# Mamba mixer in a six-stage block: input weights loaded one pair further ahead, and the squares of the gated output on ScalarE instead of GpSimd

## The chip, the cores and the metric

One NeuronCore of one Trainium2 chip runs the whole program. The time is device microseconds of one launch. The kernel before takes 1072.07 us, the median of 3 runs (1071.22 to 1075.48). Times inside the program are microseconds from the first instruction of one profiled execution.

## The reference, cut to what matters

The program is a macaron of two layers over x of shape 2 x 512 x 256 (batch, tokens, features): FFN, attention, FFN, then FFN, a Mamba-2 mixer, FFN. Only the mixer is touched:

```python
zxbcdt = hidden_states @ W_in                 # (2, 512, 256) @ (256, 8512)
z, xbc, dt = ...                              # z: 4096, x: 4096, B and C: 128 each, dt: 64 heads
xbc = silu(causal_conv1d(xbc, conv_w, conv_b))  # four taps
y = ssd(x, softplus(dt + dt_bias), A, B, C, chunk=128) + D * x
yg = y * silu(z)
rms = rsqrt(mean(yg * yg, axis=-1) + 1e-5)    # over all 4096 inner channels of a token
out = (yg * rms * norm_w) @ W_out             # back to 256 features
```

The kernel applies `rms` after the product with `W_out`, so it needs the sum of the squares of `yg` over the channels of every token, and accumulates it beside the rest.

## The kernel before, in words

The 4096 inner channels are 32 units of 128 channels (two heads each), channels on the partitions and the 512 tokens of one batch on the free axis. The two batches are worked through one after the other, 64 units in all. A **turn** g takes two units: its *front* brings units A = 2g and B = 2g+1 as far as the turned x, its *back* finishes the pair a_, b_ of the turn before. So there are 33 turns: turn 0 has a front only, turn 32 a back only, and turn 17 (called opening) also closes batch 0. `turns` (L1006) writes this order out; steady turns are in hardware loops, those at the ends of a batch are written out one by one.

Each engine runs its own order of the same turn and waits on semaphores by count (`t.at(n)`: the count that is reached once unit 2g+n has been through that step).

- **PE** (`mix_tensor`): x projection of A (L1270), then the differences of A's first head (L1289, L1290: a matmul of small tables `DM` and `DS` that gives the exponents), inter-chunk product of a_ (L1306), differences of A's second head (which waits until ACT has read the first from the one PSUM bank), intra-chunk of a_ (L1316), z projection of A, differences of B, x projection of B, inter and intra of b_, output product of a_ (L1325), turning of A's x (L1297), z projection of B, turning of B's x, output product of b_.
- **ACT** (`mix_scalar`): last tap of A (L1400), exponentials of the differences (L1406), `decays` of a_ and b_ (L1411, from the `CSE` buffers), `scale_out` (L1418), `keep_high` (L1392: the high part of a unit's weights out of the load buffer `WZX`), last tap of B, exponentials of B, a one-column Silu that brings the other activation table (L1457), `silu_x` (L1425), `silu_z` (L1430), `keep_turned` (L1436), `scale_out` of b_, `keep_high(B + 2)` ahead of `silu_z(B)` and `keep_turned(B)`, and a one-column Exp that brings the table back (L1470).
- **DVE** (`mix_vector`): three taps of A (L1555), skip, decay and sum of a_ (L1591, L1584, L1597), weights (L1563), `gate(a_)` (L1605, which writes `YG`), three taps of B, the same for b_, `gate(b_)`, then `weigh(A)`, `weigh(B)` (L1574, three instructions each) and the last weights.
- **POOL** (`mix_pool`): `keep_low(A + 2)` (L1499: low part of the weights), `add_squares` of a_ and b_ (L1517 squares `YG` into `YQ`, L1519 adds it to `YA`), `keep_low(B + 2)`.
- **SP** (`mix_sync`): issues all loads from one queue, in this order: weights of unit 2g+2 (`next_zx(0)`, L1033, 256 KB), the two `CSE` loads for turn g+1 (L1076, two rows of DRAM each, broadcast to 64 partitions per row), weights of unit 2g+3 (`next_zx(1)`), after a wait for the last differences of the turn the three small loads of `DM` and `DS` (L1038, L1039), and the two `w_out` loads (L1081), the second of which waits for `scale_out(b_)`.

The unit's weights have two load buffers, one for A units and one for B units; each is free once `keep_low` has read it (`m_wl`).

Of the kernel before, what the change touches and what calls it, by code (L numbers as in the profile page):

```python
# [18 lines left out]
ALU = mybir.AluOpType  # L19
ACT = mybir.ActivationFunctionType  # L20
# [3 lines left out]
BATCH, SEQ, DIM = 2, 512, 256  # L24
# [50 lines left out]
class Chain:  # L75
# [5 lines left out]
    def step(self, ins):  # L81
        ins.then_inc(self.sem, 1)
        self.n += 1
        return self.n
# [5 lines left out]
def macaron(nc, a, stages=6):  # L90
    ctx = ExitStack()
    with ctx:
# [5 lines left out]
        def sem(name):  # L98
            if name not in sems:
                sems[name] = ctx.enter_context(nc.semaphore(name))  # L100
            return sems[name]
# [135 lines left out]
        T1 = ma.take(2, 3 * P)  # L237
        YY = ma.take(2, SEQ)
        YG = ma.take(2, SEQ)
        YQ = ma.take(SEQ)  # L240
        YA = ma.take(2, SEQ)
        WOS = ma.take(2, DIM)
        loads_at = ma.at
# [696 lines left out]
        def att_sync(sp):  # L940
# [24 lines left out]

        MIX_CREDITS = {
            "tensor": ["m_x", "m_z", "m_xt", "m_pi", "m_py", "m_out"],
            "scalar": ["m_cv", "m_xs", "m_sz", "m_e", "m_wos", "m_wh", "m_xk"],
            "vector": ["m_c1", "m_c2", "m_conv", "m_t1", "m_t2", "m_t3", "m_yg", "m_xw"],
            "pool": ["m_sq", "m_ya", "m_wl"],  # L970
            "sync": [],
        }
        HEAD_CREDITS = {"tensor": ["m_d"], "scalar": ["m_ex"], "vector": ["m_mm"]}
# [32 lines left out]
        def turns(eng, step, close):  # L1006

            step(Turn(eng, 0), 0, None)
            with eng.Fori(0, PAIR - 2) as k:
                step(Turn(eng, k + 1), 0, 0)  # L1010
            step(Turn(eng, PAIR - 1), 0, 0)
            step(Turn(eng, PAIR), 1, 0)
            step(Turn(eng, PAIR + 1), 1, 1, opening=True)
            with eng.Fori(0, PAIR - 3) as k:
                step(Turn(eng, k + (PAIR + 2)), 1, 1)
            step(Turn(eng, LAST), 1, 1, more=False)
            step(Turn(eng, LAST + 1), None, 1, more=False)
            close(1)
# [4 lines left out]
        def mix_sync(sp):  # L1023
            sp.dma_start(BCW, a["w_bc"]).then_inc(sem("mp_loaded"), 16)
            sp.dma_start(DTW, a["w_dt"]).then_inc(sem("mp_loaded"), 16)
            sp.dma_start(DTB, a["dt_bias"].unsqueeze(0).broadcast_to([P, SH])).then_inc(sem("mp_loaded"), 16)
            sp.dma_start(AB, a["A"].unsqueeze(0).broadcast_to([P, SH])).then_inc(sem("mp_loaded"), 16)
            sp.dma_start(CVP, a["conv"]).then_inc(sem("mp_loaded"), 16)
            sp.dma_start(DP, a["D"]).then_inc(sem("mp_loaded"), 16)
            sp.dma_start(NP_, a["norm"]).then_inc(sem("mp_loaded"), 16)  # L1030

            def load_zx(par, tile):
                sp.dma_start(WZX[:, par, :, :],  # L1033
                             a["w_zx"][ds(tile, 1), :, :, :].squeeze(0)).then_inc(sem(f"zx_loaded{par}"), 16)

            def load_differences(b, tile):
                for h in range(2):
                    sp.dma_start(DM[8:10, :, h, :].bitcast(fp32), csm[b, :, ds(tile, 2), h, :]).then_inc(sem("dm_loaded"), 16)  # L1038
                sp.dma_start(DS[0:8, :, :, :].rearrange("p u h j -> p (u h j)").bitcast(fp32),  # L1039
                             csn[b, :, ds(tile, 2), :, :].rearrange("r t h j -> r (t h j)")).then_inc(sem("dm_loaded"), 16)  # L1040

            for par in range(2):
                load_zx(par, par)
            sp.wait_ge(sem("cst_ready"), 1)
            sp.dma_start(csd, pCST[0:SH, :]).then_inc(sem("csd_stored"), 16)
            for s, (part, ready) in enumerate(((CSH, "cs_hi"), (CSL, "cs_lo"))):
                sp.wait_ge(sem(ready), 2)
                for b in range(BATCH):
                    sp.dma_start(csm[b, s, :, :, :].rearrange("t h i -> (t h) i"),
                                 part[:, b * SEQ:(b + 1) * SEQ].bitcast(fp32)).then_inc(sem("csm_stored"), 16)  # L1050
            for s, (part, ready) in enumerate(((CJH, "cj_hi"), (CJL, "cj_lo"))):
                sp.wait_ge(sem(ready), 2)
                for b in range(BATCH):
                    sp.dma_start(csn[b, s * CHUNKS:(s + 1) * CHUNKS, :, :, :].rearrange("c t h j -> (t h) c j"),
                                 part[:, b * SEQ:(b + 1) * SEQ].bitcast(fp32).rearrange("p (c j) -> p c j", c=CHUNKS)
                                 ).then_inc(sem("csm_stored"), 16)
            sp.wait_ge(sem("dm_made"), 1)
            sp.wait_ge(sem("csm_stored"), 16 * 8)
            sp.wait_ge(sem("csd_stored"), 16)
            load_differences(0, 0)  # L1060

            def step(t, front, back, more=True, opening=False):
                if front is None:
                    return
                b = front

                def next_zx(par):
                    sp.wait_ge(sem("m_wl"), t.at(par))
                    if isinstance(t.g, int):
                        load_zx(par, (2 * t.g + 2 + par) % UNITS)  # L1070
                    else:
                        load_zx(par, t.tile(b, 2 + par))

                def load_cse(par):
                    sp.wait_ge(sem("m_e"), t.at(par - 2))
                    sp.dma_start(CSE[:, par, :], csd[ds(t.value(4, 2 * par - 2 * b * UNITS), 2), b * SEQ:(b + 1) * SEQ]  # L1076
                                 .unsqueeze(1).broadcast_to([2, SP, SEQ])).then_inc(sem(f"cse_loaded{par}"), 16)

                def load_wo(par):
                    sp.wait_ge(sem("m_wos"), t.at(par - 2))  # L1080
                    sp.dma_start(WO[:, par, :],  # L1081
                                 a["w_out"][ds(t.tile(b, par), 1), :, :].squeeze(0)).then_inc(sem(f"wo_loaded{par}"), 16)

                if more:
                    next_zx(0)
                load_cse(0)
                load_cse(1)
                if more:
                    next_zx(1)
                    sp.wait_ge(sem("m_d"), t.head(B, 1))  # L1090
                    if isinstance(t.g, int):
                        after = t.g + 1
                        load_differences(after // PAIR, 2 * (after % PAIR))
                    else:
                        load_differences(b, t.tile(b, 2))
                load_wo(0)
                load_wo(1)

            turns(sp, step, lambda b: None)
# [279 lines left out]
        def mix_scalar(act):  # L1379
# [7 lines left out]
            def step(t, front, back, more=True, opening=False):  # L1387
# [15 lines left out]
                def exponentials(u, h):  # L1403
                    act.wait_ge(sem("m_d"), t.head(u, h))
                    act.wait_ge(sem("m_mm"), t.head(u - 2, 1))
                    act.activation(EX[:, u, h, :], ps[:, BD_, :], ACT.Exp).then_inc(sem("m_ex"), 1)  # L1406
# [25 lines left out]
                def keep_turned(u):  # L1432
# [2 lines left out]
                    act.wait_ge(sem("m_py"), t.at(u - 2))  # L1435
                    act.activation(XTK[:, u, :], ps[:, BXT, :], ACT.Copy).then_inc(sem("m_xk"), 1)  # L1436

                fr, bk = front is not None, back is not None
                if fr:
                    last_tap(A)  # L1440
# [12 lines left out]
                if fr:  # L1453
                    last_tap(B)
                    exponentials(B, 1)
                if fr:
                    act.activation(warm[:, 0:1], ones[:, 0:1], ACT.Silu)  # L1457
                    silu_x(A)
                    silu_z(A)
                    silu_x(B)  # L1460
                    keep_turned(A)
# [4 lines left out]
                if fr:  # L1466
                    silu_z(B)
                    keep_turned(B)
                if fr:
                    act.activation(warm[:, 1:2], ones[:, 0:1], ACT.Exp)  # L1470

# [2 lines left out]
        def mix_pool(pool):  # L1474
# [37 lines left out]

            def step(t, front, back, more=True, opening=False):
                def add_squares(u):
                    pool.wait_ge(sem("m_yg"), t.at(u))
                    pool.wait_ge(sem("m_ya"), t.at(u - 1))
                    pool.tensor_tensor(YQ, YG[:, u % 2, :], YG[:, u % 2, :], ALU.mult).then_inc(sem("m_sq"), 1)  # L1517
                    pool.wait_ge(sem("m_sq"), t.at(u))
                    pool.tensor_tensor(YA[:, back, :], YA[:, back, :], YQ, ALU.add).then_inc(sem("m_ya"), 1)  # L1519

                if opening:
                    close(0)
                if more:
                    keep_low(t, A + 2)
                if back is not None:
                    add_squares(a_)
                    add_squares(b_)
                if more:
                    keep_low(t, B + 2)
# [341 lines left out]
```

## Time and profile before

| | |
|---|---|
| runs | 1072.07 us median (1071.22, 1072.07, 1075.48) |
| profiled execution, its own time | 1067.16 us |
| its span | 1065.3 us |
| mean granted TensorE clock | 0.909 of full speed over the span |
| PE busy | 874.2 us (82%) |
| DVE busy | 797.3 us (75%) |
| ACT busy | 570.1 us (54%) |
| POOL busy | 416.9 us (39%) |
| the mixer's turns | from about 392 to 982 us of the span |

"Busy" is the time with an instruction in the engine, a share of the span. PE's matmuls overlap and their ends are modelled, so how much PE has to do is read from the starts of its instructions, and not from the busy share. A releaser behind an arrow is what ended a wait. Idle time of an engine costs only where another engine waits for its next result.

### The profile page before, as it was taken

Reading aid. Unit: us, or ns where it says so; the run is one execution under the profiler, and the core shown is the slowest. Engines: PE = TensorE matmul, PEld = TensorE weight load, DVE = VectorE, ACT = ScalarE, POOL = GpSimd, SP = SyncE. Lnnn points to the kernel's source line nnn. Section 1 sums busy time; section 2 is a strip of 40 time slices with the busy share of each in tenths; the row PEclk is TensorE's granted clock in tenths of the full one; section 3 lists DMA queues with packets and bytes.
Section 4 is the critical chain, followed back from the end, with each engine's and each line's share of the span. In section 5 each row is a group of like instructions: output and inputs, shape, how many; then the busy total and the mean of one; then the engine's idle time right before and its main releaser. Section 6 shows DMA issues by size and latency. Waiting matters only on the chain. (4 is left out here: it accounts for less than half of the span.)

```text
span 1065.3 us, 18312 instructions
## 1 busy us (share of the span) xinstructions
PE 874.2 (82%) x5344; PEld 702.2 (66%) x5344; DVE 797.3 (75%) x1292; ACT 570.1 (54%) x974; POOL 416.9 (39%) x356
## 2 busy tenths in 40 slices
PE   4836677786795568999989999999999999998695
PEld 3733467675684346777767777777777777777484
DVE  4994442489655648898989888888988889888654
ACT  2512222143553437666676666767666666766273
POOL 2443332034465113343434444344443434343474
PEclk8977665699897869999999999999999999999898
DMA  5011522100001112121222222122222212221001
GB/s 192 1 45 29 65 40 31 55 5 1 1 0 40 29 57 78 68 83 56 78 68 79 73 72 79 61 77 67 78 73 69 82 58 83 63 79 40 0 1 40
DMA packets 71617, 58.49 MB, mean 55 GB/s; under 512 B 37344, under 2 KB 53472, under 8 KB 71456
## 3 DMA queue, kind: packets, MB, share of 16 engines
q1 hardware_dynamic: 71584, 58.08, 18.6%
q8 instruction: 17, 0.28, 0.1%
q14 instruction: 16, 0.13, 0.0%
HBM read 53.61 MB, written 4.46 MB: 55 GB/s over the span
## 5 line engine op out<-in xcount | busy, mean ns | idle before, releaser
L1499 POOL TENSOR_TENSOR HL<-arena,HH 128x512 fp32r<-128x512 f32 x64 | 72.9, 1139 | 278.6 <-ACT HH L1392 240.1
L1555 DVE SCALAR_TENSOR_TENSOR arena<-ps,arena 128x511 f32<-128x511 f32 (+2 forms) x192 | 143.6, 748 | 46.4 <-ACT arena L1400 29.9
L1574 DVE TENSOR_TENSOR arena<-arena 128x384 f32<-128x384 f32 (+2 forms) x192 | 131.4, 739 | 32.1 <-ACT arena L1436 32.1
L1517 POOL TENSOR_TENSOR arena<-arena 128x512 f32<-128x512 f32 x64 | 85.8, 1341 | 111.1 <-DVE arena L1605 111.1
L1325 PE MATMUL ps<-arena 128*128 128x256 f32 x512 | 127.1, 390 | 0.4 <-DVE arena L1605 0.4
L1270 PE MATMUL ps<-XH,HH 128*128 128x512 f32 x256 | 113.5, 443 | 3.6 <-POOL HL L1499 3.6
L1406 ACT ACTIVATE arena<-ps 128x512 f32<-128x512 f32 x128 | 75.7, 592 | 67.3 <-PE ps L1290 67.3
L1563 DVE TENSOR_TENSOR arena<-arena 128x512 f32<-128x512 f32 x128 | 110.3, 862 | 0.0
L424 PE MATMUL ps<-XH,ring 128*128 128x512 f32 x224 | 90.6, 405 | 18.5 <-DVE arena L518 14.5
L1325 PEld LDWEIGHTS ps<-arena 128*128 128x128 f32 x512 | 91.6, 189 | 19.4 <-issue 5.3
L1270 PE MATMUL ps<-XL,HH 128*128 128x512 f32 x256 | 101.8, 397 | 0.0
L1270 PE MATMUL ps<-XH,HL 128*128 128x512 f32 x256 | 101.7, 397 | 0.0
L1306 PEld LDWEIGHTS ps<-arena 128*128 128x128 f32 x768 | 95.5, 191 | 6.7 <-issue 1.6
L1306 PE MATMUL ps<-arena 128*128 128x128 f32 x768 | 96.1, 275 | 1.8 <-DVE arena L1584 1.4
L424 PE MATMUL ps<-XL,ring 128*128 128x512 f32 x224 | 89.1, 398 | 0.0
L1519 POOL TENSOR_TENSOR arena<-arena 128x512 f32<-128x512 f32 x64 | 84.0, 1313 | 5.0
L1289 PE MATMUL ps<-negm,identb 128*128 128x512 bf16 x128 | 50.6, 395 | 38.0 <-ACT arena L1406 37.2
L1392 ACT ACTIVATE HH<-arena 128x512 fp32r<-128x512 f32 x62 | 39.0, 628 | 71.0 <-DMA arena<-in_w_zx 69.7
L1290 PE MATMUL ps<-DM,ring 128*128 128x512 f32 x128 | 75.5, 590 | 0.0
L1316 PE MATMUL ps<-arena 128*64 128x128 f32 x1024 | 71.0, 280 | 0.5 <-DVE ssq L1539 0.5
L436 PE MATMUL ps<-ring,HH 128*128 128x256 f32 x224 | 57.7, 293 | 9.5 <-DVE HL L525 9.5
L357 POOL CAST ring<-W 128x512 fp32r (+5 forms) x56 | 35.2, 648 | 77.2 <-PE ps L436 50.3
(211 smaller groups left out, 1924.1 us busy)
## 6 DMA issues: line engine op xcount, KB each, us to landing
arena<-in_w_zx SPq DMA_DIRECT2D x64, 256.0 KB, 4.4
arena<-cs_rows SPq DMA_DIRECT2D x64, 256.0 KB
arena<-in_w_out SPq DMA_DIRECT2D x64, 128.0 KB, 4.3
W<-in_w SPq DMA_DIRECT2D x1, 2304.0 KB, 10.3
arena<-in_w_gu SPq DMA_DIRECT2D x1, 1536.0 KB, 15.6
feature_rows<-arena SPq DMA_DIRECT2D x8, 192.0 KB, 2.6
arena<-feature_rows SPq DMA_DIRECT2D x24, 64.0 KB, 3.0
X<-in_x SPq DMA_DIRECT2D x1, 1024.0 KB, 5.9
```

Source lines behind the costliest of these rows:

```text
L424: mm = pe.matmul(ps[:, 4 + 2 * n + g, :], ring[:, par, (2 * g + k) * P:(2 * g + k + 1) * P], part[:, k, n * HALF:(n + 1) * HALF], start=(k ...
L1270: mm = pe.matmul(ps[:, bank, :], w[:, par, k, col:col + P], x[:, k, front * SEQ:(front + 1) * SEQ], start=(n == 1), stop=(n == 3 * DK))
L1290: pe.matmul(ps[:, BD_, :], DS[:, u, h, :], DM[:, u, h, :], start=False, stop=True).then_inc(sem("m_d"), 1)
L1306: mm = pe.matmul(ps[:, BPI, (dst - 1) * P:dst * P], XW[:, u % 2, n, :], GO[:, back, n, :], start=(n == parts[0]), stop=(n == parts[-1]))
L1325: mm = pe.matmul(ps[:, BO0 + c // 2, (c % 2) * DIM:(c % 2 + 1) * DIM], YG[:, u % 2, c * P:(c + 1) * P], WOS[:, u % 2, :], start=False, sto ...
L1406: act.activation(EX[:, u, h, :], ps[:, BD_, :], ACT.Exp).then_inc(sem("m_ex"), 1)
L1499: pool.tensor_tensor(WL[:, u % 2, :, :], WZX[:, u % 2, :, :], WH[:, u % 2, :, :].bitcast(fp32), ALU.subtract).then_inc(sem("m_wl"), 1)
L1517: pool.tensor_tensor(YQ, YG[:, u % 2, :], YG[:, u % 2, :], ALU.mult).then_inc(sem("m_sq"), 1)
L1519: pool.tensor_tensor(YA[:, back, :], YA[:, back, :], YQ, ALU.add).then_inc(sem("m_ya"), 1)
L1555: dve.scalar_tensor_tensor(CV[:, u, s:SEQ], ps[:, BX, 0:SEQ - s], CVP[:, ds(t.tile(front, u), 1), TAPS - 1 - s:TAPS - s].squeeze(1), CV[:, ...
L1563: dve.tensor_tensor(MM[:, u, h, :], EX[:, u, h, :], GM[:, front * CHUNKS:(front + 1) * CHUNKS, :].rearrange("p c i -> p (c i)"), ALU.mult) ...
L1574: ins = dve.tensor_tensor(XW[:, u, lo:lo + n, :].rearrange("p c (h e) -> p c h e", h=2), blocks(XTK[:, u, 0:n * P]), D6[:, front, lo:lo + ...
```

## The change

It has two parts. In the first, SP loads the weights of the A unit two turns ahead instead of one: unit 4 is loaded in turn 0, after a wait for `keep_low(A + 2)` of the same turn, and unit 2 ahead of all turns. The B unit's load moves from behind the `CSE` loads to the head of the turn, in the place that the A load had. `load_wo(0)` moves ahead of the A load and of the small tables. Two more turns are written out instead of looped (the last loop turn of each batch). In the second, ACT squares `YG` into a `YQ` that now has two buffers, for a_ behind B's exponentials and for b_ behind `keep_turned(B)`, and POOL only adds.

```diff
-        YQ = ma.take(SEQ)
+        YQ = ma.take(2, SEQ)
...
         def turns(eng, step, close):

             step(Turn(eng, 0), 0, None)
-            with eng.Fori(0, PAIR - 2) as k:
+            with eng.Fori(0, PAIR - 3) as k:
                 step(Turn(eng, k + 1), 0, 0)
+            step(Turn(eng, PAIR - 2), 0, 0)
             step(Turn(eng, PAIR - 1), 0, 0)
             step(Turn(eng, PAIR), 1, 0)
             step(Turn(eng, PAIR + 1), 1, 1, opening=True)
-            with eng.Fori(0, PAIR - 3) as k:
+            with eng.Fori(0, PAIR - 4) as k:
                 step(Turn(eng, k + (PAIR + 2)), 1, 1)
+            step(Turn(eng, LAST - 1), 1, 1)
             step(Turn(eng, LAST), 1, 1, more=False)
...
             load_differences(0, 0)
+            sp.wait_ge(sem("m_wl"), 1 + CREDIT)
+            load_zx(0, 2)
...
-                def next_zx(par):
-                    sp.wait_ge(sem("m_wl"), t.at(par))
+                def next_zx(u, ahead):
+                    sp.wait_ge(sem("m_wl"), t.at(u))
                     if isinstance(t.g, int):
-                        load_zx(par, (2 * t.g + 2 + par) % UNITS)
+                        load_zx(u % 2, (2 * (t.g + ahead) + u % 2) % UNITS)
                     else:
-                        load_zx(par, t.tile(b, 2 + par))
+                        load_zx(u % 2, t.tile(b, 2 * ahead + u % 2))
...
                 if more:
-                    next_zx(0)
+                    next_zx(B, 1)
                 load_cse(0)
                 load_cse(1)
+                load_wo(0)
+                if more and not (isinstance(t.g, int) and t.g + 2 > LAST):
+                    next_zx(A + 2, 2)
                 if more:
-                    next_zx(1)
                     sp.wait_ge(sem("m_d"), t.head(B, 1))
...
-                load_wo(0)
                 load_wo(1)
...
+                def squares(u):
+                    act.wait_ge(sem("m_yg"), t.at(u))
+                    act.wait_ge(sem("m_ya"), t.at(u - 2))
+                    act.activation(YQ[:, u % 2, :], YG[:, u % 2, :], ACT.Square).then_inc(sem("m_sq"), 1)
...
                 if fr:
                     last_tap(B)
                     exponentials(B, 1)
+                if bk:
+                    squares(a_)
                 if fr:
                     act.activation(warm[:, 0:1], ones[:, 0:1], ACT.Silu)
                     silu_x(A)
...
                     silu_z(B)
                     keep_turned(B)
+                if bk:
+                    squares(b_)
                 if fr:
                     act.activation(warm[:, 1:2], ones[:, 0:1], ACT.Exp)
...
                 def add_squares(u):
-                    pool.wait_ge(sem("m_yg"), t.at(u))
+                    pool.wait_ge(sem("m_sq"), t.at(u))
                     pool.wait_ge(sem("m_ya"), t.at(u - 1))
-                    pool.tensor_tensor(YQ, YG[:, u % 2, :], YG[:, u % 2, :], ALU.mult).then_inc(sem("m_sq"), 1)
-                    pool.wait_ge(sem("m_sq"), t.at(u))
-                    pool.tensor_tensor(YA[:, back, :], YA[:, back, :], YQ, ALU.add).then_inc(sem("m_ya"), 1)
+                    pool.tensor_tensor(YA[:, back, :], YA[:, back, :], YQ[:, u % 2, :], ALU.add).then_inc(sem("m_ya"), 1)
```

## Rows read from the trace of the kernel before

**Rows 1.** Waits, 405 to 985 us: waiter <- releaser: us in total, times, longest
```profile
ACT HH L1392 <- DMA arena<-in_w_zx: 69.7, 29, 3.0
...
PE ps L1289 <- ACT arena L1406: 36.5, 30, 1.7
...
PE ps L1289 <- DMA ring<-csj_split: 0.6, 2, 0.4
```

**Rows 2.** PE timeline, one turn: start us, us, engine line operation [idle before <-releaser]
```profile
607.76 0.58 PE L1270 MATMUL ps<-XH,HH 128*128 128x512 f32 x1
...
609.79 1.50 PE L1306 MATMUL ps<-arena 128*128 128x128 f32 x12
612.32 0.39 PE L1289 MATMUL ps<-negm,identb 128*128 128x512 bf16 x1 [1.03 <-ACT arena L1406]
...
621.98 0.60 PE L1297 MATMUL ps<-ident,arena 128*128 128x128 f32 x4
...
624.40 2.00 PE L1325 MATMUL ps<-arena 128*128 128x256 f32 x8
626.04 0.58 PE L1270 MATMUL ps<-XH,HH 128*128 128x512 f32 x1
```

**Rows 3.** Timeline of ACT, the same turn
```profile
607.99 0.63 ACT L1392 ACTIVATE HH<-arena 128x512 fp32r<-128x512 f32 x1 [2.11 <-DMA arena<-in_w_zx]
...
609.61 1.28 ACT L1470 ACT_TABLE_LOAD   x1
...
611.02 0.76 ACT L1400 ACTIVATE arena<-ps,arena 128x512 f32<-128x512 f32 x1
611.68 0.59 ACT L1406 ACTIVATE arena<-ps 128x512 f32<-128x512 f32 x1
...
620.44 0.62 ACT L1425 ACTIVATE arena<-arena 128x512 f32<-128x512 f32 x1
...
622.64 0.64 ACT L1425 ACTIVATE arena<-arena 128x512 f32<-128x512 f32 x1 [1.11 <-DVE arena L1591]
...
626.38 0.63 ACT L1392 ACTIVATE HH<-arena 128x512 fp32r<-128x512 f32 x1 [2.22 <-DMA arena<-in_w_zx]
```

**Rows 4.** Timeline of SP's DMA issues, the same turn
```profile
612.96 1.30 SPq L1076 DMA_DIRECT2D arena<-cs_rows  x2
614.52 2.07 SPq L1033 DMA_DIRECT2D arena<-in_w_zx  x1
```

**Rows 5.** DMA throughput from 612 to 632 us, 40 slices of 0.5 us
```profile
GB/s 0 0 0 0 20 41 53 41 49 49 86 78 152 328 57 61 82 90 213 53 49 49 49 49 49 49 109 219 68 266 260 16 0 0 0 0 0 0 0 0
```

**Rows 6.** Timeline of PE, the one turn without the gap
```profile
721.66 0.58 PE L1270 MATMUL ps<-XH,HH 128*128 128x512 f32 x1
...
725.09 0.39 PE L1289 MATMUL ps<-negm,identb 128*128 128x512 bf16 x1
...
738.83 0.58 PE L1270 MATMUL ps<-XH,HH 128*128 128x512 f32 x1
```

**Rows 7.** Timeline of ACT in that turn
```profile
723.77 0.78 ACT L1400 ACTIVATE arena<-ps,arena 128x512 f32<-128x512 f32 x1 [0.71 <-PE ps L1270]
```

**Rows 8.** ACT line that squares in the FFN: duration ns min/median/max
```profile
L489 ACT ACTIVATE arena<-arena x32: 613/622/626, 285.5 to 1049.8; 128x512 f32<-128x512 f32 x32
```

**Rows 9.** POOL groups, 405 to 985 us: busy us, mean ns | idle before
```profile
L1517 POOL TENSOR_TENSOR arena<-arena 128x512 f32<-128x512 f32 x62 | 83.8, 1351 | 104.3 <-DVE arena L1605 104.3
L1519 POOL TENSOR_TENSOR arena<-arena 128x512 f32<-128x512 f32 x62 | 81.5, 1314 | 4.9
```

**Rows 10.** Timeline of DVE, the turn of groups 2 and 3
```profile
609.73 1.19 DVE L1574 TENSOR_TENSOR arena<-arena 128x384 f32<-128x384 f32 x3 [0.72 <-ACT arena L1436]
...
611.94 2.54 DVE L1555 SCALAR_TENSOR_TENSOR arena<-ps,arena 128x511 f32<-128x511 f32 x3 [0.42 <-ACT arena L1400]
...
623.65 0.69 DVE L1605 TENSOR_TENSOR arena<-arena 128x512 f32<-128x512 f32 x1
624.26 3.03 DVE L1574 TENSOR_TENSOR arena<-arena 128x384 f32<-128x384 f32 x3
```

More of the change, by code:

```diff
@@ L967, in macaron @@
             "tensor": ["m_x", "m_z", "m_xt", "m_pi", "m_py", "m_out"],
-            "scalar": ["m_cv", "m_xs", "m_sz", "m_e", "m_wos", "m_wh", "m_xk"],
+            "scalar": ["m_cv", "m_xs", "m_sz", "m_e", "m_wos", "m_wh", "m_xk", "m_sq"],
             "vector": ["m_c1", "m_c2", "m_conv", "m_t1", "m_t2", "m_t3", "m_yg", "m_xw"],
-            "pool": ["m_sq", "m_ya", "m_wl"],
+            "pool": ["m_ya", "m_wl"],
             "sync": [],
```

## The prediction

> **What bounds the kernel now.** I began with the page: PE is the busiest engine (874 us of 1065), and the mixer's turns, 392 to 982 us, are over half of the span. Then the waits over those turns [rows 1]: PE waits for one thing, 36.5 us in 30 waits, at a differences matmul (L1289) for ACT's exponential. ACT waits 69.7 us in 29 waits for the weights' DMA. The timeline of PE puts the two together [rows 2]. A turn runs from the x projection at 607.76 to the next at 626.04, 18.28 us, and everything in it follows on the work before but for one idle of 1.03 us ahead of 612.32: the second differences of A need the bank that ACT's exponential frees, and that ends at 611.68 + 0.59 = 612.27 [rows 3]. Backwards on ACT: last tap at 611.02, table load from 609.61, `keep_high(B + 2)` at 607.99, which sat 2.11 us on the DMA [rows 3]. The next turn has the same 2.22 us.
>
> Why so late, when SP issued that load at 614.52, 11.9 us before it is used at 626.38 [rows 4, 3]? The two `CSE` loads issued from 612.96 on are ahead of it. The throughput strip stays near 49 GB/s, under a sixth of the best slice, for most of 12 us, and only then rises for the rest [rows 5]: 2 x 256 KB (page, part 6) at 49 GB/s are 10.7 us. What is queued behind them on the same few engines waits. The Trainium skill has the reason (DMA: Bandwidth & Descriptors, "Why a DMA increments its semaphore by 16 and not by 1"): the number of engines is the largest up to 16 that divides the slowest dimension of both patterns, here 2, and on this queue they are the lowest-numbered. By that rule the `DM` loads, whose slowest dimension is also 2, sit wholly behind `CSE`. The strip agrees with two slow engines; on sixteen the 512 KB would be through in under 3 us and no load late.
>
> The trace holds the test of the claim. In the turn at 721.66 PE has no gap: second differences at 725.09, 3.43 after the start instead of 4.56, and the next turn at 738.83, a period of **17.17 us** [rows 6]. There ACT's last tap waits for PE [rows 7]. So 17.17 is PE's own work per turn and the floor.
>
> **Part 1, the loads.** The B load takes the place of the A load, issued about 3 us into the turn, ahead of `CSE`. It is used 12 us later. The A load is queued behind `CSE` but is used a turn later. So ACT's DMA waits go (69.7 us, all at B: 29 waits in some 30 turns, and the A load is not waited for in [rows 3]). What is late next on ACT: `keep_high(B + 2)` starts 2.1 earlier, so the last tap could start at 608.9, but x's projection ends then; in [rows 7] it starts 2.11 after the turn. Its exponential ends 0.66 + 0.59 later, at 3.36, and PE comes free at about 3.4 (609.79 + 1.50 is 3.53 after the start, with the overlap of two groups taken off; [rows 2, 6]). The gap closes: **-36.5 us** at most, -0.6 more for the table waits [rows 1].
>
> What the reordering adds: `w_out` of a_ (128 KB) and the A load are now ahead of the small tables, where before only the B load was. 128 KB at the strip's 260 to 328 GB/s [rows 5] are 0.4 to 0.5 us. The tables are due at the first differences, 1.57 after the start (609.33). Before, PE waited for them in 2 of 30 turns, so they land in general just before 627.6, that is up to 14.6 after the first `CSE` issue at 612.96; call it 14.4 (an estimate). After: `CSE` issue 4.05 into the turn (1.94 behind the last tap, as 612.96 against 611.02), + 14.4 + 0.45 = 18.9, due at 17.17 + 1.57 = 18.74. A wait of PE's also moves the next due time, so half of the difference counts: **+0.1 us a turn**, bounds 0 (landing jitter in our favour) and 0.5 (the B load, issued shortly before `CSE`, costs it its own 0.7 too).
>
> **Part 2, the squares.** ACT's Square of this shape takes 622 ns [rows 8]; on POOL it was 1351 [rows 9]. On ACT:
> - `squares(a_)` ahead of the Silu table. `gate(a_)` is long done there, so no wait. `silu_x(A)`, before 620.44 to 621.06, comes 0.6 later while PE's turning of A, due 621.98, comes no later: it had 0.9 of slack, 0.3 remains. `silu_z(A)` follows by 0.52 and keeps some 0.1 to 0.2 ahead of z of B. `silu_x(B)` waited 1.11 us for DVE and takes up the rest [rows 3]. Cost 0 to 0.2 us a turn, I take 0.05.
> - `squares(b_)` ahead of the Exp table. Without the DMA wait the table load would start at 607.5; with the square at 608.1, the last tap could start 1.41 later, at 609.5 [rows 3], and is due at 607.76 + 2.11 = 609.87. Hidden with 0.35 to spare; if that cover were gone it would be 0.6 a turn.
> - Could a Square force a table load? None stands at L489, between Silu and Copy. At `squares(a_)` the set is the one of Exp, and no row squares in it. The Trainium skill (ScalarE: Activation LUTs, "Table sets: the hidden batching unit") says that cheap functions are filler in every set but that one missing costs a switch, so calls should be batched by set. By the first half the sum stands; by the second it is a rival below. It puts a switch at 2.66 us with the drain; here load and one-column Exp together take 1.41 us up to the last tap [rows 3], and the sum goes by that.
>
> On DVE and POOL: POOL's pair of instructions behind `gate(b_)` slows `weigh(A)`: 3.03 us against 1.19 for `weigh(B)`, same three shapes [rows 10]. That 1.84 goes, since POOL now starts only when ACT has squared, about 0.4 into the turn (608.1). But then POOL's add (1.31) and `keep_low(B + 2)` (1.14, the page's group of L1499) fall on `weigh(B)` and the last weights, which lay mostly free before. Without POOL they would end at 1.6 (start 609.73 - 2.11, then 1.19 and a weights instruction of 0.7). If each POOL instruction holds one of DVE's back until its own end, POOL is through at 2.9 and DVE 0.55 later, at 3.4. DVE's next work, the taps of A, could start at 3.03 (0.92 after the last tap, as 611.94 against 611.02). From there DVE runs without a pause to the end of `gate(b_)`: 624.34 - 611.94 = 12.40 [rows 10]. PE's last product starts just behind it (624.40, [rows 2]) and 1.64 later the next turn. So DVE's period is 3.03 + 12.40 + 0.06 + 1.64 = 17.13, nothing to spare, and each tenth by which POOL holds the taps back is lost: bounds 0 and 0.4 us, I take **+0.15 a turn**. The gate itself was tight before too, so DVE becomes the second bound beside PE.
>
> **Sum.** -36.5 - 0.6 + 30 x (0.1 + 0.05 + 0.15) = -28.1. The last turn ends with 0.62 + 1.31 for the squares of b_ instead of 1.35 + 1.31: -0.7, hidden for batch 0. The two extra written-out turns and the wait ahead of all turns no row prices; the instructions are the same, so I take 0, bounds -1 to +1. For jitter of three near ties I give back 1.8. Total **-27 us**: 1067.16 becomes 1040 for a profiled execution, and the median, 4.9 above it, 1072.07 becomes **1045**. That is a turn of about 17.5. All bounds low: 1034. All high (0.5 + 0.2 + 0.4 = 1.1 a turn): -4, 1068.
>
> **Rivals.**
> - *Nothing new is waited for* (12%): the floor of 17.17, -37 us, 1035. For it: the turn at 721.66. Against: there POOL still started behind the gate, and no `w_out` stood ahead of the tables.
> - *The tables' loop or POOL on DVE gives back half* (15%): 0.6 to 1 us a turn stay, 1053 to 1065. For it: both are within 0.3 us of the path above. Against: they don't add, as a later product also moves the tables' due time.
> - *The Exp set lacks Square* (3%): a load of 1.28 us at `squares(a_)` besides the one at the Silu. `silu_x(A)` has 0.3 us left, so PE waits 1.0 or more a turn: 30 us back and a little more, 1075 to 1081. Against: Silu and Square share a set at L489, so the load would only move ahead by one instruction. That the squares then leave the sum at 1045 is likelier even here.
> - *SP is held at the turn's head, slower* (5%): the B load now stands first in SP's queue and waits for `keep_low(B + 2)`, and that for POOL's add, that for ACT's square. Both `CSE` loads are behind it. From the point where `keep_low(B + 2)` ends later than 3.6 us into the turn, `CSE`, due to be issued at 4.05, slides, and with it the tables 14.85 behind. By my times it ends at 2.9. If DVE holds POOL back as POOL holds DVE and it ends at 5.5, `CSE` goes out at 6.0, the tables land at 20.85, and a turn is 18.8 (they are due 1.57 into it, some of the shift shared with the turn before), against 17.17 + 36.5 / 30 = 18.4 now: +12 us, 1084.
>
> **How the numbers follow.** The forecast has 65% with 1038 to 1053. I count faster or slower beyond 0.5% (5 us), about what can be told from no change here. The range 1036 to 1062 leaves out the low rival's end, the top of the half case and both slow ones. Faster: 65 + 12 + nearly all of 15 = 0.90; same 0.03; slower 0.07, the last two rivals with something for mishaps.
>
> **What would show it.** The wait of L1392 for the DMA near 0. PE's wait at L1289 for L1406 from 36.5 to under 5 us. `weigh(A)` near 1.2 and `weigh(B)` above it. Small new waits of PE: at L1289 for the tables' DMA, at L1325 for `gate(b_)`. 32 table loads each at L1457 and L1470 and none at the new squares. A turn of 17.3 to 17.7 us. I am wrong if the turn stays above 18.2, which would mean that `CSE`'s loop or DVE, and not the late weights, set it, or if the gap ahead of the second differences stays though the DMA wait is gone.

## The result and the profile after

The changed kernel takes 1035.11 us, the median of 4 runs (1033.86 to 1037.25), against 1071.64 us before in 4 runs: ratio 0.9656, 95% interval 0.9625 to 0.9688. In a later set it was 1034.65 against 1071.23 (0.9676, 0.9634 to 0.9718). So it gained 36.5 us where 27 were forecast, and the time lies 0.9 us below the range.

The page after, span and busy times (first lines), the DMA issues (last lines; KB each, us to landing):

```profile
span 1035.5 us, 18188 instructions
...
PE 876.7 (85%) x5308; PEld 705.4 (68%) x5344; DVE 801.4 (77%) x1292; ACT 604.4 (58%) x1038; POOL 340.8 (33%) x292
...
arena<-in_w_zx SPq DMA_DIRECT2D x64, 256.0 KB, 2.9
...
arena<-in_w_out SPq DMA_DIRECT2D x64, 128.0 KB, 8.7
```

Busy time moved as the diff says: ACT 34 us more, POOL 76 less, PE and DVE nearly the same. PE has no less to do than before; it waits less. The waits from 405 to 955 us, to be held against [rows 1]:

```profile
POOL arena L1531 <- ACT arena L1446: 208.7, 62, 7.6
...
ACT arena L1405 <- PE ps L1275: 26.1, 56, 0.9
ACT arena L1430 <- DVE arena L1603: 25.7, 30, 0.9
...
DVE arena L1586 <- ACT arena L1441: 16.2, 33, 1.3
...
PE ps L1302 <- ACT arena L1441: 6.2, 24, 0.4
...
PE ps L1294 <- DMA ring<-csj_split: 1.1, 2, 0.9
```

ACT's waits for the weights' DMA (69.7 us) and PE's for the exponential (36.5 us) are no longer in the list. One caution on the 2.9 us of the page's weights line: it is a median over two kinds of loads. The loads of B, now ahead of `CSE`, land 2.5 to 2.8 us after their issue. Those of A, now behind it, still take 6.4 to 8.8, but they are used a turn later. Before, the loads ahead of `CSE` (A) took 2.9 to 4.6 us and those behind it (B) 11.6 to 12.7. ACT's last tap (L1405) now waits for PE. A wait of PE's is new: 6.2 us in 24 waits at L1302, the turning of B's x, for ACT's `keep_turned(A)` (L1441), which empties the one PSUM bank that the turning writes. The timeline of PE in one looped turn shows one of them (to be held against [rows 2]):

```profile
583.99 0.58 PE L1275 MATMUL ps<-XH,HH 128*128 128x512 f32 x1
...
586.01 1.50 PE L1311 MATMUL ps<-arena 128*128 128x128 f32 x12
587.43 0.59 PE L1295 MATMUL ps<-DM,ring 128*128 128x512 f32 x1
...
599.33 0.63 PE L1302 MATMUL ps<-ident,arena 128*128 128x128 f32 x4 [0.24 <-ACT arena L1441]
599.83 2.00 PE L1330 MATMUL ps<-arena 128*128 128x256 f32 x8
601.47 0.58 PE L1275 MATMUL ps<-XH,HH 128*128 128x512 f32 x1
```

The second differences stand 3.44 after the turn's start, as in [rows 6], and the turn is 17.48 us instead of 18.28. The timeline of ACT in the same turn:

```profile
598.07 0.64 ACT L1430 ACTIVATE arena<-arena 128x512 f32<-128x512 f32 x1 [0.90 <-DVE arena L1603]
598.61 0.58 ACT L1441 ACTIVATE arena<-ps 128x512 f32<-128x512 f32 x1
```

That of DVE (to be held against [rows 10]):

```profile
583.74 3.13 DVE L1586 TENSOR_TENSOR arena<-arena 128x384 f32<-128x384 f32 x3 [0.44 <-ACT arena L1441]
586.79 0.68 DVE L1575 TENSOR_TENSOR arena<-arena 128x512 f32<-128x512 f32 x1
587.39 2.53 DVE L1567 SCALAR_TENSOR_TENSOR arena<-ps,arena 128x511 f32<-128x511 f32 x3
...
597.24 0.74 DVE L1603 SCALAR_TENSOR_TENSOR arena<-arena,ps 128x512 f32<-128x512 f32 x1
...
599.08 0.69 DVE L1617 TENSOR_TENSOR arena<-arena 128x512 f32<-128x512 f32 x1
599.69 1.09 DVE L1586 TENSOR_TENSOR arena<-arena 128x384 f32<-128x384 f32 x3
```

And that of POOL, around the turn's start:

```profile
584.19 1.29 POOL L1531 TENSOR_TENSOR arena<-arena 128x512 f32<-128x512 f32 x1 [5.72 <-ACT arena L1446]
585.44 1.28 POOL L1513 TENSOR_TENSOR HL<-arena,HH 128x512 fp32r<-128x512 f32 x1
```

`weigh(A)` (599.69) now takes 1.09, `weigh(B)` (583.74) 3.13: the hold moved from one to the other [rows 10]. DVE's taps start at 587.39, 3.40 into the turn, after work that POOL held up. ACT's last tap, which they also need, was through at 586.86. From there DVE has no pause: `skip(b_)` (L1603) ends 10.59 later, `silu_x(B)`, `keep_turned(A)` and PE's turning of B hang on it, and 1.64 behind the start of the last product comes the next turn. DVE's chain sets this turn, through ACT to PE. PE's wait at L1302 comes first. The wait for `gate(b_)` that was forecast is all but tied with it: the gate ends at 599.77 and the product starts at 599.83.

Where the time went, from the starts of the turns on PE, in two profiled executions each (before 1065.3 and 1071.3 us of span, after 1035.5 and 1030.0):

| part of the mixer | before | after | difference of the means |
|---|---|---|---|
| to the start of turn 2 | 95.7, 96.9 | 96.1, 95.6 | -0.4 |
| 28 ordinary turns, mean of one | 18.47, 18.47 | 17.42, 17.42 | -29.4 in all |
| turn 17, with the closing of batch 0 | 21.9, 23.1 | 20.2, 20.4 | -2.2 |
| turns 31 and 32 and the close | 30.4, 30.9 | 27.8, 27.8 | -2.8 |
| the mixer | 665.0, 668.1 | 631.8, 631.4 | -35.0 |

The "ordinary" turns are 2 to 16 and 18 to 30. Of the looped ones after, all but turn 2 (17.67) and turn 18 (17.43) are 17.47 to 17.49 us in the first execution; the four written-out ones (14, 15, 16, 30) are 17.00 to 17.08 in both. Before, the turns ran from 18.1 to 19.2, but for turn 18, which follows the longer turn 17: it was 17.17 and 17.15, and is the turn of [rows 6].

### The profile page after: what moved, and what is told of

Read it like the earlier page. It is cut to its first block and busy times, and to the rows that moved or that the text cites. A ratio compares the mean times of both kernels' runs of the same rounds, so it can differ in the third digit from the quotient of the medians.

```text
span 1035.5 us, 18188 instructions
## 1 busy us (share of the span) xinstructions
PE 876.7 (85%) x5308; PEld 705.4 (68%) x5344; DVE 801.4 (77%) x1292; ACT 604.4 (58%) x1038; POOL 340.8 (33%) x292
## 3 DMA queue, kind: packets, MB, share of 16 engines
q1 hardware_dynamic: 71584, 58.08, 19.2%
## 5 line engine op out<-in xcount | busy, mean ns | idle before, releaser
L1513 POOL TENSOR_TENSOR HL<-arena,HH 128x512 fp32r<-128x512 f32 x64 | 84.4, 1319 | 222.0 <-ACT HH L1397 182.0
L1531 POOL TENSOR_TENSOR arena<-arena 128x512 f32<-128x512 f32 x64 | 83.3, 1302 | 215.7 <-ACT arena L1446 215.7
L1586 DVE TENSOR_TENSOR arena<-arena 128x384 f32<-128x384 f32 (+2 forms) x192 | 127.3, 718 | 16.2 <-ACT arena L1441 16.2
L1575 DVE TENSOR_TENSOR arena<-arena 128x512 f32<-128x512 f32 x128 | 118.0, 923 | 0.0
L1311 PEld LDWEIGHTS ps<-arena 128*128 128x128 f32 x768 | 95.6, 191 | 5.9 <-issue 1.6
L1295 PE MATMUL ps<-DM,ring 128*128 128x512 f32 x128 | 74.9, 585 | 0.3 <-DMA ring<-csj_split 0.3
L1405 ACT ACTIVATE arena<-ps,arena 128x512 f32<-128x512 f32 x64 | 49.8, 778 | 29.5 <-PE ps L1275 26.4
L1321 PEld LDWEIGHTS ps<-arena 128*64 128x64 f32 x1024 | 55.1, 136 | 15.1 <-issue 10.5
L424 PEld LDWEIGHTS ps<-XH,ring 128*128 128x128 f32 x224 | 43.9, 196 | 28.3 <-issue 8.4
L319 PE MATMUL ps<-ident,arena 128*128 128x128 f32 x96 | 22.4, 416 | 45.4 <-DVE arena L304 45.4
```

The source lines that it names most:

```text
L424: mm = pe.matmul(ps[:, 4 + 2 * n + g, :], ring[:, par, (2 * g + k) * P:(2 * g + k + 1) * P], part[:, k, n * HALF:(n + 1) * HALF], start=(k ...
L1295: pe.matmul(ps[:, BD_, :], DS[:, u, h, :], DM[:, u, h, :], start=False, stop=True).then_inc(sem("m_d"), 1)
L1311: mm = pe.matmul(ps[:, BPI, (dst - 1) * P:dst * P], XW[:, u % 2, n, :], GO[:, back, n, :], start=(n == parts[0]), stop=(n == parts[-1]))
L1321: mm = pe.matmul(ps[h * SP:(h + 1) * SP, BPY, c * P:(c + 1) * P], XTK[:, u % 2, c * P + h * SP:c * P + (h + 1) * SP], MM[:, u % 2, h, c * ...
L1513: pool.tensor_tensor(WL[:, u % 2, :, :], WZX[:, u % 2, :, :], WH[:, u % 2, :, :].bitcast(fp32), ALU.subtract).then_inc(sem("m_wl"), 1)
L1531: pool.tensor_tensor(YA[:, back, :], YA[:, back, :], YQ[:, u % 2, :], ALU.add).then_inc(sem("m_ya"), 1)
```

## The experiments

The ratios are to the kernel before on the same chip. Turn lengths are the distances of PE's x projections of A.

**Theory.** Before, the turn was a ring that closes through the DMA queue: `CSE` loads issued at 612.96, B's weights behind them used at 626.38, 13.42 later; from `keep_high` over the table load, last tap, exponential and `decays` to the next `CSE` loads 4.97 (607.99 to 612.96), [rows 3, 4]. 13.4 + 5.0 = 18.4. The sum itself proves nothing, as the two parts are cut out of one distance between two `keep_high`; what tests the ring is to lengthen one part of it (squares_only) or to shorten the other (loads_only, before_cse16). **Rivals:** the squares' move to ACT, by relieving DVE, brings a good part; or B's weights were late for another reason than `CSE`. After the change, the theory says that DVE's chain sets the looped turn; the rivals are the tables' landing and ACT.

### loads_only

The edit, against the kernel after (comments sum up lines left out):

```diff
-                if bk:
-                    squares(a_)          # and squares(b_); on ACT
...
-                    pool.wait_ge(sem("m_sq"), t.at(u))
+                    pool.wait_ge(sem("m_yg"), t.at(u))
                     pool.wait_ge(sem("m_ya"), t.at(u - 1))
+                    pool.tensor_tensor(YQ, YG[:, u % 2, :], YG[:, u % 2, :], ALU.mult).then_inc(sem("m_sq"), 1)
+                    pool.wait_ge(sem("m_sq"), t.at(u))
```

> The changed kernel with its loads, but the squares again on GpSimd. Theory 1 (before, a turn was a ring through the DMA queue: CSE loads issued, B's weights land 13.4 us later, then keep_high, table load, last tap, exponential, decays, next CSE loads, 18.3 to 18.9 us): the loads alone cut the ring; what is left is DVE's chain, longer than in the changed kernel because weigh(A) again costs 3.0 instead of 1.1 us. Turn 17.6 to 17.8 us, 1038 to 1044 us. Theory 2 (the squares on ScalarE carry a good part): 1050 us or more.

1043.21 us, ratio 0.9736 (0.9701 to 0.9772), looped turn 17.75. So the first part alone brings 28 us of the 36. DVE's timeline shows what sets this turn:

```profile
583.58 4.93 DVE L1579 TENSOR_TENSOR arena<-arena 128x384 f32<-128x384 f32 x6
588.42 0.68 DVE L1568 TENSOR_TENSOR arena<-arena 128x512 f32<-128x512 f32 x1
589.03 2.52 DVE L1560 SCALAR_TENSOR_TENSOR arena<-ps,arena 128x511 f32<-128x511 f32 x3
```

Both `weigh` together take 4.93 without a pause; the taps start at 589.03, 3.67 into the turn (585.36), 0.27 later than in the changed kernel. The turn is 0.27 longer.

### squares_only

The edit, against the kernel before, which keeps its loads; POOL's squaring is taken out as in the change:

```diff
+                if bk:
+                    squares(a_)          # ahead of the Silu table
...
+                if bk:
+                    squares(b_)          # ahead of the Exp table
```

> The kernel before with its loads, but the squares on ScalarE. Theory 1 (ring through the DMA queue): the Square of b_ stands in that ring, between keep_turned(B) and the table load, so each turn gets its 0.6 us longer in full: turn about 19.0 us, +15 to +20 us, 1087 to 1092 us. Theory 2 (DVE's relief by GpSimd is worth something by itself): not slower than before, 1060 to 1072 us.

1087.51 us, ratio 1.0142 (1.0099 to 1.0186), ordinary turns 19.13 on average, 0.66 more than before. The second part alone makes the kernel 1.4% slower: a small change, but the interval leaves out 1. ACT's timeline:

```profile
596.24 0.63 ACT L1392 ACTIVATE HH<-arena 128x512 fp32r<-128x512 f32 x1 [1.38 <-DMA arena<-in_w_zx]
...
597.73 0.63 ACT L1441 ACTIVATE arena<-arena 128x512 f32<-128x512 f32 x1
598.38 1.28 ACT L1479 ACT_TABLE_LOAD   x1
...
615.13 0.63 ACT L1392 ACTIVATE HH<-arena 128x512 fp32r<-128x512 f32 x1 [1.32 <-DMA arena<-in_w_zx]
```

and SP's issue of the `CSE` loads between the two:

```profile
601.73 1.30 SPq L1076 DMA_DIRECT2D arena<-cs_rows  x2
```

From `keep_high` to the `CSE` issue it is 5.49 instead of 4.97, from there to the next `keep_high` 13.40, as before. ACT's waits for the DMA got shorter (1.38 against 2.11) and the kernel slower: the length of the wait was not the price of the ring.

### before_cse16

```diff
-                    sp.dma_start(CSE[:, par, :], csd[ds(t.value(4, 2 * par - 2 * b * UNITS), 2), b * SEQ:(b + 1) * SEQ]
-                                 .unsqueeze(1).broadcast_to([2, SP, SEQ])).then_inc(sem(f"cse_loaded{par}"), 16)
+                    for h in range(2):
+                        sp.dma_start(CSE[h * SP:(h + 1) * SP, par, :],
+                                     csd[ds(t.value(4, 2 * par + h - 2 * b * UNITS), 1), b * SEQ:(b + 1) * SEQ]
+                                     .broadcast_to([SP, SEQ])).then_inc(sem(f"cse_loaded{par}"), 16)
...
-                    act.wait_ge(sem(f"cse_loaded{u % 2}"), t.loads(-1))
+                    act.wait_ge(sem(f"cse_loaded{u % 2}"), t.value(32, 0))
```

> The kernel before; only each CSE load, one DMA with slowest dimension 2, is issued as two DMAs of 64 partitions each. Theory 1 (the CSE loads sit on two DMA engines and hold up whatever follows): spread over all engines they take a few us, B's weights land within 5 us of their issue, ACT's wait for them and PE's gap go: turn 17.5 to 17.8 us, 1036 to 1046 us. Theory 2 (B's weights are late because SP issues them late or HBM is busy): as before, 1068 to 1076 us.

1045.55 us, ratio 0.9751 (0.9713 to 0.979), looped turn 17.75, that of loads_only to the hundredth. The loads stand where they stood, and the weights' landing (line L1033) has become short:

```profile
DMA to landing us min/median/max: 2.4/2.8/4.3
```

Before, the loads of B took 11.6 to 12.7 us, each read by itself, and those of A 2.9 to 4.6; now none takes over 4.3. So it was the two slow DMAs of `CSE` that held the weights behind them, and either cure, to be ahead of them or to spread them, does the same. That the shape decides on how many engines a DMA runs is the rule of the Trainium skill that the prediction cites (DMA: Bandwidth & Descriptors, "Why a DMA increments its semaphore by 16 and not by 1"). The run agrees with it in its effect; the traces show no numbers of engines.

### before_again and after_again

No edit; second executions with a profile.

> The kernel before once more, unchanged, for a second profiled execution. The first had 1067.2 us, 4.5 us under the median of the others. Theory A (turns vary with the landing of the DMA, since it is in the ring): the mixer's turns differ from execution to execution and their sum explains most of the difference, turns 18.5 to 18.7 us on average. Theory B (the other stages differ, by the granted TensorE clock): turns as in the first profile, the stages outside the mixer longer by 3 to 5 us.

> The changed kernel once more, unchanged, for a second profiled execution. Its first had 1037.25 us at a mean granted clock of 0.895; that of the kernel before had 1067.16 us at 0.909. Theory A (turns of the changed kernel no longer carry the DMA's jitter, and executions differ by the stages outside the turns): the 30 turn intervals sum to 539.8 us again, within 0.5, whatever the whole takes. Theory B (they vary as those of before, 572.1 and 573.2): 538 to 541 us.

Before: 1071.3 us of span at a granted clock of 0.899 (first 1065.3 at 0.909). Its 10 runs have a median of 1069.72 us. From the first x projection to the start of turn 31 it is 573.2 us (first 572.1). Of the 6.0 us between the two executions, 2.9 lie outside the mixer, just under the 3 to 5 that theory B expected, and 3.1 in the mixer: 1.2 before turn 2, 1.2 in turn 17, 0.5 at the end. The 28 ordinary turns, which hold the ring, differ by 0.1. So theory A is out, and B holds in the main; that the clock did it is not shown for the stages outside the mixer, while in turn 17 the clock is seen to be low for longer (see below). After: 1030.0 at 0.911 (first 1035.5 at 0.895), the same stretch 541.2 against 539.8, all of the 1.4 in the turns 0 and 1 (33.2 against 31.9), so theory A missed its 0.5 and B's 541 was just passed. At like clock the pairs differ by 35.3 (0.909 and 0.911) and 35.8 us (0.899 and 0.895).

### low_first

```diff
                     add_squares(a_)
-                    add_squares(b_)
                 if more:
                     keep_low(t, B + 2)
+                if back is not None:
+                    add_squares(b_)
```

> The changed kernel; GpSimd does keep_low(B + 2) ahead of the add of b_ instead of behind it. Theory 1 (DVE's chain sets the looped turn of 17.48 us, and it starts 0.35 us late because GpSimd's add and keep_low both fall on weigh(B) and the last weights): keep_low moves beside weigh(A), where DVE has 0.44 us to spare, DVE's taps start 0.2 to 0.35 us earlier, turn 17.15 to 17.3 us, 1028 to 1031 us. Theory 2 (the turn is set by ACT's table loads or by the small tables' landing): as the changed kernel, 1033 to 1037 us.

1029.17 us, ratio 0.9571 (0.953 to 0.9612). Looped turns 17.0 to 17.5 but for turn 2 (17.78), most of them 17.1 to 17.2. DVE's timeline, around the start of a turn at 562.10:

```profile
561.12 3.29 DVE L1587 TENSOR_TENSOR arena<-arena 128x128 f32<-128x128 f32 x4
564.33 0.68 DVE L1576 TENSOR_TENSOR arena<-arena 128x512 f32<-128x512 f32 x1
565.12 2.54 DVE L1568 SCALAR_TENSOR_TENSOR arena<-ps,arena 128x511 f32<-128x511 f32 x3
```

and POOL's:

```profile
560.85 1.30 POOL L1513 TENSOR_TENSOR HL<-arena,HH 128x512 fp32r<-128x512 f32 x1 [3.89 <-ACT HH L1397]
562.34 1.58 POOL L1531 TENSOR_TENSOR arena<-arena 128x512 f32<-128x512 f32 x1 [0.19 <-ACT arena L1446]
```

The taps start 3.02 into the turn instead of 3.40, and most turns are 0.33 shorter. So it was DVE's chain that set the looped turn. Now PE waits for the small tables' DMA a few times (3.0 us in 6 waits).

### add_under_taps and add_under_taps_cse16

```diff
                 if back is not None:
+                    if more:
+                        pool.wait_ge(sem("m_cv"), t.at(A + 2))
                     add_squares(b_)
```

> As low_first, and GpSimd's add of b_ waits until the last tap of the next A is done, so that it runs beside DVE's taps, which read PSUM. Theory 1 (GpSimd holds back only DVE's instructions with two SBUF inputs): weigh(B) takes 1.1 us, taps start as soon as ACT's last tap allows, turn 17.1 to 17.2 us (PE's own work), 1027 to 1030 us; no better than low_first by more than 3 us. Theory 2 (the taps are held as well): taps of A grow by 1 us, turn 17.8 us or more, 1043 us.

> add_under_taps with each CSE load issued as two DMAs of 64 partitions. Theory 1 (the turns of add_under_taps between 17.0 and 17.75 us scatter because the small tables, behind CSE on the slow engines, land on the deadline): PE's waits for the tables' DMA go, all looped turns at 17.0 to 17.15, 3 to 5 us less than add_under_taps, 1022 to 1025 us. Theory 2 (the scatter has another source): 1026 to 1028 us.

1027.12 us, ratio 0.954 (0.9495 to 0.9585): no more than noise from low_first. DVE's taps and POOL's add beside them, from the two engines' timelines:

```profile
574.32 2.52 DVE L1570 SCALAR_TENSOR_TENSOR arena<-ps,arena 128x511 f32<-128x511 f32 x3
```
```profile
575.02 1.27 POOL L1531 TENSOR_TENSOR arena<-arena 128x512 f32<-128x512 f32 x1 [1.18 <-ACT arena L1446]
```

The taps are as short as without it, so POOL holds DVE's instructions on two SBUF operands and not these. It is the operand in PSUM that matters and not the kind of instruction: in the trace of the kernel before, the decay (L1584, a TENSOR_TENSOR like `weigh`, with one operand in PSUM) began three times while a POOL instruction still had 0.46 to 0.72 us to run (at 676.36, 694.55 and 716.08), and took 0.55 us as always. Turns scatter from 17.0 to 17.75, and PE waits for the tables (waits from 405 to 925 us):

```profile
PE ps L1294 <- DMA ring<-csj_split: 2.3, 5, 0.9
PE ps L1295 <- DMA ring<-csj_split: 1.7, 5, 0.4
```

With the `CSE` loads split these waits are gone, the looped turns are 16.96 to 17.16 but for turn 18 (17.26), and the kernel takes 1023.82 us (1022.76 to 1028.23), ratio 0.9576 (0.9528 to 0.9623). The interval overlaps that of add_under_taps, whose runs had a slower kernel before beside them, so the 3 us rest on the turns (530.2 against 533.0 us up to turn 31), not on the ratios.

### written_out, written_out_taps, written_out_taps_cse16

```diff
-            with eng.Fori(0, PAIR - 3) as k:
+            for k in range(PAIR - 3):
                 step(Turn(eng, k + 1), 0, 0)
...
-            with eng.Fori(0, PAIR - 4) as k:
+            for k in range(PAIR - 4):
                 step(Turn(eng, k + (PAIR + 2)), 1, 1)
```

> The changed kernel with all 33 turns written out instead of looped. Theory 1 (the four written-out turns at 17.04 us are shorter than the looped 17.48 because DVE's taps come 0.22 us quicker per unit without register work, and DVE sets the turn): all turns 17.0 to 17.1 us, 24 x 0.44 = 10 us less, 1023 to 1027 us. Theory 2 (code seven times as long is fetched in time only while it is short): some turns stall on instruction loads, 1035 us or more, with gaps on all engines at once.

> add_under_taps with all turns written out. Theory 1 (with DVE relieved twice PE's own work is the only bound): turn 16.8 to 17.0 us, 1018 to 1024 us, or 17.04 and 1025 us if the tables' loop (landing 14.6 us after the CSE issue at 4.05, due at 1.57 of the next turn) then holds it. Theory 2: as for written_out.

> written_out_taps with the split CSE loads. Theory 1: its turns are at 16.85 us but for a few at 17.0 to 17.2 (landing of the tables); those go, 1.5 to 2.5 us less, about 1018 to 1019 us. Theory 2: no difference, 1020 to 1021 us, since PE is the only bound.

written_out: 1025.39 us, ratio 0.9533 (0.9493 to 0.9574); ordinary turns 16.9 to 17.6, 17.13 on average. written_out_taps: 1020.52, ratio 0.9497 (0.9455 to 0.954), ordinary turns at 16.82 to 16.86 but for eight. written_out_taps_cse16: 1019.56 (1016.72 to 1020.58), ratio 0.9523 (0.948 to 0.9566), ordinary turns at 16.85 but for one at 16.93. The last two can't be told apart by the ratios; the turns of the last sum to 1.6 us less, as its theory 1 had it. DVE in written_out_taps:

```profile
576.35 0.68 DVE L1578 TENSOR_TENSOR arena<-arena 128x512 f32<-128x512 f32 x1
578.05 2.32 DVE L1570 SCALAR_TENSOR_TENSOR arena<-ps,arena 128x511 f32<-128x511 f32 x3 [1.02 <-ACT arena L1405]
```

The three taps take 2.32 instead of 2.53 and DVE now waits 1.02 for ACT's last tap: PE alone is the bound. The program grows (on the larger of the two instruction queues 40 fetches instead of 19, 0.66 MB instead of 0.31), and no gap came of it. The last two versions beat both kernels: some 15 us under the changed kernel, 52 to 55 under the one before.

## Why the prediction was wrong, point by point

- **What bounded the kernel.** Right in what was to go: the wait for B's weights, `CSE` ahead of them, the gap of PE behind (loads_only, before_cse16). But it was read as a chain within a turn and not as the ring that it was. The size was therefore taken from PE's 36.5 us of waits, 18.4 us a turn, where the turns measure 18.47: some 1.8 us over 28 turns.
- **Both stalls go, gap closed.** Right: no DMA wait of ACT's, no wait of PE's for the exponential.
- **Tables: +0.1 a turn.** Too dear. PE waited for them 1.4 us in all (the 1.1 above and 0.3 at L1295). No trace shows their landing by itself. In the looped turns DVE's chain was longer and moved the time at which they are due, and once DVE is relieved PE does wait for them (3.0 us in low_first, 4.0 in add_under_taps), so they land near the time worked out. Two near ties were added up where the longer one covers the other.
- **Squares on ACT: +0.05.** The costs were hidden as said: 0.63 us each, 32 table loads at each of the two lines as before and none at the squares. The missed step is "takes up the rest": `silu_x(B)` still waits for DVE, and PE's turning of B waits for `keep_turned(A)` behind it. In the turn of [rows 3] that ended at 623.76 and PE began at 623.91: a near tie already, which the prediction had not looked at. It is the new wait at L1302.
- **DVE and POOL: +0.15, bounds 0 and 0.4.** The mechanism held, with the taps at 3.40 as worked out for the case that each POOL instruction holds one of DVE's. The size was at the upper end: 17.48 - 17.17 = 0.31. With 3.40 in place of 3.03 the prediction's own sum for DVE's period gives 17.50; it had both figures and took less than half of the difference. Together with the two above and the jitter I charged 10.8 us, 0.36 a turn; the 24 looped ones among the ordinary turns took 0.31.
- **Written-out turns: 0.** The step that failed most clearly. Before, the ring hid that DVE's three taps take 2.32 us there and 2.53 in the loop; now the four written-out ones among the ordinary turns take 17.04 and not the 17.5 forecast, 1.9 us. They are below the floor of 17.17, which a looped turn had shown and which is not PE's own work alone: written out and with no engine in the way that is 16.85 (written_out_taps_cse16).
- **Turns 17 and 31 and the end.** Taken as one gap each, 0.9 us by the forecast's rate per turn, and 0.7 for the last square: 2.5 us in all. They gained 2.2 + 2.8 = 5.0. The 0.7 came as forecast (turn 32 up to the close 11.4 us before, 10.7 after, in both pairs). Turn 31, which is written out, went from 19.0 and 19.4 to 17.05. In turn 17 TensorE's clock came in beside the gap: before, PE waited 1.44 us for the exponential and 0.53 for the closing's sum, and then the granted clock was 0.59 from 706.8 to 711.0 us. The z projection of A, six matmuls, took 2.60 us from its first start to the differences behind it (708.33 to 710.93), against 1.50 in the same place after (694.32 to 695.82). In the second execution of before it lasted longer (waits of 1.54 and 0.37, then 0.50 from 712 to 716 us, which is the lower of the clock's two levels, 1.2 GHz), and the turn took 23.1. After, the waits in that place were 0.34 and 0.57 (0.81 and 0.27 in the second execution), and the clock stayed at 1.00 through turn 17. No term of the prediction held this. That the shorter waits kept the clock up fits all four traces; no run tests it.
- **From the profile to the median.** The 4.9 us between the profiled execution and the median before were carried over unchanged. That execution had a clock of 0.909; the one of after had 0.895 and lay 2.1 above its median. The forecast for a profiled execution, 1040, was 3 us off, that for the median 10. The 3 are luck: the second profiled execution, at 0.911, took 1031.67. The gain of 27 compares with 35.5 at like clock.
- **The turn.** "About 17.5" is what looped turns take. Of the rivals none came; the time of the "nothing new is waited for" one, 1035, was met by another way, with new waits in the looped turns and more gained elsewhere. The range ended at 1036 although that rival and the low bounds (1034) had been worked out: it cut off what it should have held.

In sum: 26.3 of gain was forecast for 30 turns, 24.5 for the 28 ordinary ones; these gave 29.4. Of the 4.9 between, 1.9 are the written-out turns, some 1.1 the looped ones (17.48 for 17.53) and some 1.8 the ring's longer turn before. Turns 17 and 31 and the end gave 2.5 more than forecast, and the start 0.4. What is left, 1.5 between the 35.0 of the mixer and the 36.5 of the medians, is less than the stages outside the mixer differ from execution to execution (400.3 and 403.2 us before, 403.7 and 398.6 after). The mechanism was right in its main part; what failed are terms put at nothing or too small.

## What to carry to other kernels

When a wait repeats in every turn, follow it backwards until it meets itself: the price is the length of the ring and not the idle time seen on any engine, and work that looks hidden behind the wait but stands in the ring costs in full (squares_only: +16 us for 0.6 us a turn, beside a wait of 2 us). Then list what is next, near ties by their maximum and not their sum. And compare profiled executions with profiled ones at like clock before a difference is put on a median.

## What the runs showed of the hardware

- A broadcast load of 2 x 64 partitions from two DRAM rows runs at some 49 GB/s [rows 5]. Weights loads issued behind two of them landed 11.6 to 12.7 us after their issue; with the broadcast cut by its outer dimension in two DMAs, 4.3 us at most (before_cse16).
- GpSimd's instructions hold DVE's that read two SBUF operands (`weigh`, 1.09 to 3.13 us) but not those that read PSUM and SBUF (the taps, 2.52 beside an add and 2.53 without; the decay, 0.55 either way).
- After PE's waits of 1.44 and 0.53 us in turn 17 of the kernel before, the granted clock was 0.59 over the next 4.2 us; after waits of 0.34 and 0.57 in the kernel after it stayed at 1.00.
- A hardware loop is not free on a full DVE: three taps take 2.53 us in the loop and 2.31 written out, and the turn of a kernel that DVE bounds was 0.44 us longer in it (17.48 against 17.04). That the registers from which a looped instruction takes its addresses are the reason is a guess; no run separates it.
- PE's own work looked like 17.17 us a turn in the one turn without a gap and was 16.85 written out with no engine in the way (written_out_taps_cse16).
